# A two-round graph network with an edge MLP: the add of the shifted x in round two moves from GpSimd to VectorE

**Trace summary.** One profiled execution on the slowest core, in us unless ns is written; L12 is line 12 of the kernel. 1 busy time (PEld: TensorE's weight loads), 2 busy tenths in 40 slices (PEclk: granted clock), 3 DMA queues, 4 the chain that ended last, 5 costly groups with the idle time before them and its releaser, 6 DMA issues.

```text
span 2883.0 us, 53972 instructions
## 1 busy us (share of the span) xinstructions
PE 2100.9 (73%) x15433; PEld 1879.5 (65%) x15433; DVE 2332.1 (81%) x8137; ACT 2016.7 (70%) x5708; POOL 1785.3 (62%) x2717
## 2 busy tenths in 40 slices
PE   0200028999999886577777777788289999999988
PEld 0100028888889876467667676677168888887877
DVE  4999848888889784499999799899868787777665
ACT  0039966888888594476666566667488999988766
POOL 4025667777777726787676765664377776765540
PEclk9999999999999887778888788878589999999879
DMA  0059957888888665245544455444356665655443
GB/s 14 1 216 383 370 199 239 280 278 279 277 286 283 206 241 168 78 148 157 157 150 145 144 158 157 125 150 138 123 143 179 181 177 171 173 166 158 142 116 104
DMA packets 262164, 523.50 MB, mean 182 GB/s; under 512 B 101225, under 2 KB 102260, under 8 KB 261864
## 3 DMA queue, kind: packets, MB, share of 16 engines
q1 hardware_dynamic: 217325, 451.15, 45.9%
q0 software_dynamic: 43680, 68.58, 11.0%
q10 hardware_dynamic: 859, 0.23, 0.0%
HBM read 324.98 MB, written 194.81 MB: 180 GB/s over the span
## 4 chain that ended last, share of the span: by engine, by line
PE 37%; DVE 28%; POOL 13%; ACT 12%; issue 6%; DMA 3%; SPq 1%; POOLq 0%; ACTq 0%; DVEq 0%
PE ps L1263 17%; POOL got_f_ L702 12%; DVE hot_ L938 7%; ACT rows_f_ L1079 6%; PE ps L1298 6%; PE ps L1308 5%; PE ps L1248 4%; DVE stat_b_ L873 4%; PE ps L1279 3%; DVE stat_a_ L873 3%; DMA got_f_<-table,src_of 3%; DVE hot_p_ L767 2%; DVE y_f_ L1002 2%; DVE low_f_ L912 2%; ACT rows_f_ L1116 1%
## 5 line engine op out<-in xcount | busy, mean ns | idle before, releaser
L702 POOL DMA_INDIRECT got_f_<-table,src_of x1365 | 1448.7, 1061 | 703.7 <-issue 369.4
L1263 PE MATMUL ps<-hot_,high_f_ 128*96 128x304 f32 (+46 forms) x3750 | 1020.7, 309 | 303.5 <-DVE hot_ L938 300.7
L1263 PE MATMUL ps<-hot_,low_f_ 128*96 128x304 f32 (+46 forms) x3750 | 991.2, 303 | 0.0
L1263 PEld LDWEIGHTS ps<-hot_,high_f_ 128*96 128x96 f32 (+1 forms) x3750 | 684.0, 182 | 381.7 <-issue 215.7
L938 DVE TENSOR_SCALAR hot_<-node_at,dst_of 128x368 fp32r<-128x368 f32 (+33 forms) x1875 | 837.7, 486 | 37.8 <-PE ps L1263 36.1
L1263 PEld LDWEIGHTS ps<-hot_,low_f_ 128*96 128x96 f32 (+1 forms) x3750 | 687.1, 183 | 32.4 <-issue 0.2
L1104 ACT ACTIVATE y_f_<-ps,ds 128x96 f32<-128x96 f32 x1568 | 386.5, 372 | 247.8 <-POOL rows_f_ L689 174.0
L1092 ACT COPY z_f_<-ps 97x1024 f32<-97x1024 f32 (+2 forms) x294 | 300.5, 1022 | 193.7 <-PE ps L1263 192.9
L1248 PE MATMUL ps<-ident_f,in_f_ 128*97 128x128 f32 (+1 forms) x1568 | 223.3, 290 | 265.5 <-DMA in_f_<-table 265.5
L873 DVE BATCH_NORM_STATS2 stat_a_<-y_f_ 128x6 f32<-128x96 f32 x1952 | 383.9, 242 | 2.9 <-ACT y_f_ L1104 2.9
L1248 PEld LDWEIGHTS ps<-ident_f,in_f_ 128*97 128x97 f32 (+1 forms) x1568 | 195.8, 179 | 265.8 <-DMA in_f_<-table 265.8
(11 more groups left out here) (117 smaller groups left out, 2816.3 us busy)
## 6 DMA issues: line engine op xcount, KB each, us to landing
x_f_<-in_x SPq DMA_DIRECT2D x146, 384.0 KB, 5.4
table<-rows_f_ SPq DMA_DIRECT2D x98, 396.0 KB
in_f_<-table SPq DMA_DIRECT2D x98, 396.0 KB
table<-rows_f_ SPq DMA_DIRECT2D x98, 392.0 KB
in_f_<-table SPq DMA_DIRECT2D x98, 392.0 KB
table<-rows_f_ SPq DMA_DIRECT2D x98, 388.0 KB
in_f_<-table SPq DMA_DIRECT2D x98, 388.0 KB
skip<-x_f_ SPq DMA_DIRECT2D x97, 384.0 KB, 3.5
```

Of the source, the lines that this page charges most:

```text
L702: pool.indirect_dma_start(out=got_f[g][:, u * w:(u + 1) * w], out_offset=None, in_=table[:, :], in_offset=bass.IndirectOffsetOnAxis(ap=src ...
L1263: last = pe.matmul(acc[0:w, h, :].rearrange("m (s p) -> m s p", p=P)[:, :, p0:p0 + pw], part[:, u * wide_w:u * wide_w + w], hot_view(slot, ...
```

**Starting point.**

- median of three runs: 2889.8 us
- profiled execution: 2884.79 us, span 2883.0 us
- mean granted TensorE clock: 0.899 of full speed
- busy share of the span: TensorE 73%, VectorE 81%, ScalarE 70%, GpSimd 62%
- round one: about 400 to 1085 us
- round two: about 1085 to 2083 us
- round three: from about 2083 us to the end

**Computes.**

```python
def _layer(h, src, dst, norm, n_nodes, W, b, g, be):
    h = h @ W
    msg = h[src] * norm[:, None]
    h = jax.ops.segment_sum(msg, dst, num_segments=n_nodes) + b
    h = jnp.tanh(h)
    mu = jnp.mean(h, axis=-1, keepdims=True)
    var = jnp.mean(jnp.square(h - mu), axis=-1, keepdims=True)
    h = (h - mu) * jax.lax.rsqrt(var + LN_EPS)
    return h * g + be
...
h = jnp.maximum(_layernorm(x, axis=-1), 0.0)
x = x + gnn0(h)      # two _layer calls, self loops added, norm = deg^-1/2 of both ends
h = jnp.maximum(_layernorm(x, axis=-1), 0.0)
x = x + gnn1(h)      # relu(x[src] + edge_attr) summed by dst, then a two-layer MLP
```

**Change tried.** In round two VectorE adds x itself, right behind its multiplication by g, and takes the second statistics of the same block right behind the add, eight blocks back instead of eleven. The function `add_x` and its places between the gathers go. SyncE's stores of round two follow 14 blocks behind instead of 16, and its x loads come two blocks earlier in its order. VectorE's loop ends after nine extra steps instead of twelve.

```diff
-                lag = (9, 16)[layer]
+                lag = (9, 14)[layer]
...
-                    j = i + (2, -1)[layer]
+                    j = i + (2, 1)[layer]
...
-                added_n = 0
-
-                def add_x(i):
-                    k = i % X_RING
-                    pool.wait_ge(x_in_f[k], 16 * (len(range(k, BLOCKS, X_RING)) + i // X_RING + 1))
-                    if i % 4 == 0 and stored_before(2, i // 4):
-                        pool.wait_ge(stored[i // 4 % 3], stored_before(2, i // 4))
-                    pool.wait_ge(gained_f, i + 1)
-                    pool.tensor_tensor(row_slabs(i, D + 2)[:, :, 0:D], y_f[i % Y_RING][:, :, :], x_f[k][:, :, :], ALU.add
-                                       ).then_inc(summed_f, 1)
-
...
-                        if layer == 1 and b_layer == 1:
-                            while added_n < min(BLOCKS, plan.last_use[b_q] - 10):
-                                add_x(added_n)
-                                added_n += 1
...
-                if layer == 1:
-                    for i in range(added_n, BLOCKS):
-                        add_x(i)
...
-                for i in range(BLOCKS + (3 if layer == 0 else 12)):
+                for i in range(BLOCKS + (3 if layer == 0 else 9)):
...
                                           gain1_f[:, :].unsqueeze(1).to_broadcast([P, S, D]), ALU.mult
                                           ).then_inc(gained_f, 1)
                         tick()
-                    k = i - 11
-                    if layer == 1 and 0 <= k < BLOCKS:
-                        to = row_slabs(k, D + 2)
+                        j, to = k % X_RING, row_slabs(k, D + 2)
+                        dve.wait_ge(x_in_f[j], 16 * (len(range(j, BLOCKS, X_RING)) + k // X_RING + 1))
+                        if k % 4 == 0:
+                            batch_free(2, k // 4)
+                        dve.wait_ge(gained_f, k + 1)
+                        dve.tensor_tensor(to[:, :, 0:D], y_f[k % Y_RING][:, :, :], x_f[j][:, :, :], ALU.add
+                                          ).then_inc(summed_f, 1)
+                        tick()
                         dve.wait_ge(summed_f, k + 1)
                         at = moments(stat_b[k // 4 % 2], k, to[:, :, 0:D])
```

**Forecast.** VectorE was taken to bound round two: 830 us of work, 49 of remaining idle and 15 of new idle give 894 us, 104 less than 998. That predicts 2786 us for the kernel, range 2758 to 2835.

**Effect.** The kernel now needs 4.0% less time.

The changed kernel takes 2773.69 us (median of four runs, 2765.97 to 2776.51) against 2887.45 us before in the runs beside it: a ratio of 0.9601 with a 95% interval of 0.9576 to 0.9625, 113.8 us less.

The account below looks back on a forecast made before the run.

Parts of the forecast that it names:

- The stretching goes with the adds: Round two: VectorE's one-hots, multiplication, splits and layernorm chain run 138.1 us longer beside GpSimd's adds; all of it goes with them.
- the first rival: Round two: the stretching comes from GpSimd's gathers and stays, so the round takes 1032 us, 34 slower, about 2924; chance 3%.
- The add's price: Round two: 98 adds on VectorE cost 98 us including two waits per block on the instruction ahead; bounds 86 and 108.
- VectorE's work in the round: Round two: VectorE's 870.3 us, less 138.1 of stretching, plus 98 for the adds, gives 830 us.
- The idle time that stays: Round two: of VectorE's 127.7 us idle, 78.9 go and 48.8 stay, mostly (39.8) for high parts of gathered rows.
- the new idle time: Round two: at the shorter pace gathers and TensorE have less slack, adding 15 us of VectorE idle; bounds 0 and 80.7.
- The straight line between round one and round two: VectorE's wait for high parts, 120.5 us at 7.0 us a block and 39.8 at 10.2, would add 25 at 9.2.
- The bound passes on: Round two: gathers, casts and TensorE's uneven blocks bring 40 to 81 us new idle; gain 28 to 75, some 2838; 17%.
- The new add contends with the gathers: Round two: each VectorE add waits for a gather, 92 us come back, gain only 12, about 2878; chance 3%.
- The waits for x and for the stores: Round two: VectorE's add waits for loaded x and, every fourth block, stores of three batches back; both priced at nothing.
- TensorE isn't in the way: Round two: TensorE, busy for 712 us, would need 803 us at round one's share, under the forecast 894.
- The rule on a saturated VectorE: Skill advice to offload a saturated VectorE to ScalarE or GpSimd; by that alone round two becomes 1032 us.

**Why the prediction was right.**

*The stretching goes with the adds (138.1 us): right in place and size.* The one-hots were forecast near 266 and are 268.1, the chain's 21 groups near 165.4 and are 165.6, the multiplication near 91.8 and is 92.1. The run with adds that nobody waits for brings 140 us back. So the first rival, that the stretching is the gathers', is out.

*The add's price (98 us, bounds 86 and 108): right.* Without it VectorE is busy for 735.19 us instead of 828.69, so it takes 93.5 us of busy time; with 6.8 us of idle time before it and 1.9 before the second statistics that is 102. Leaving it out saved 95.7 us, and there the statistics still wait for the instruction just ahead, now the multiplication.

*VectorE's work in the round (830 us): near.* It is busy for 828.7 us, but the 830 has the add's two waits in it; with their 8.7 us of idle time it comes to 837.

*The idle time that stays (48.8) and the new idle time (15, bounds 0 and 80.7): the mis-sized term.* The idle time is 54.3 us in all, and 45.6 instead of 64 without the 8.7 that belong to the add (49 and 50 in the two later runs of the changed kernel). So no new idle time arose, where I had put 15. At the one-hots it rose by 2 us, and the wait for the high parts even fell, from 39.8 to 34.3. The straight line between round one and round two was the wrong measure, because it took the whole wait to go with the pace. The traces say otherwise: before, 30.2 of the 39.8 us fall in the first 55 us of the round, after it 28.5 of the 34.3 in the first 49, while the first rows are gathered. Behind that start the wait was 9.5 us and is 5.7, and it is still 9.8 in the run without the add, at 8.1 us a block; round one, at 7.0, has 84.6 us of it behind its first 55 us. Round one also has heavier DMA (260 GB/s against 161 in the changed round two); which of the two makes its wait no run separates. This is the step that I trusted least. By it the round was forecast 18 us too long, by VectorE's work 7 us too short, and the difference is the 11 us by which it came out shorter (883 for 894): the forecast lies a little closer than its terms.

*The bound passes on (the second rival): it did not.* VectorE is busy for 593.92 of the 610 us in the middle, and an add more or less on it moves the round by 81 and 94 us.

*The new add contends with the gathers (the third rival): wrong.* It takes 959 ns on average between 1300 and 1700 us, among gathers, and 959 again in the last 16 blocks, after 1860 us, where GpSimd has no gather left. (In the order with the statistics between, where it doesn't wait for the instruction just ahead, it takes 940.)

*The waits for x and for the stores, priced at nothing: right.* The add's idle time is 6.8 us, all told, near what the wait for the multiplication comes to (0.10 us in the block shown, in 55 blocks). The waits for x and for the stores show no row.

*TensorE isn't in the way: right.* It is busy for 697 of 883 us and still waits 122.8 us for one-hots.

*The rule on a saturated VectorE (the Trainium skill, "Perfetto Trace Analysis", Optimizing Scalar/DVE Operations).* To count the add only as work put on the bound, with nothing taken off it, gives 1032 us for the round. The run in which GpSimd keeps adding while VectorE has the moved add as well is that case, and its round takes 1026. With GpSimd's adds gone it takes 883. This agrees with the second half of that section, the shared port, though no row shows the port itself.

**What to carry to other kernels.**

Before work is moved from a saturated VectorE to GpSimd, or back, set the same VectorE instructions against a stage in which GpSimd runs something else: if they are longer beside GpSimd's elementwise work, that difference is part of the price of the work, and here it was larger (138 us) than doing the work on VectorE itself (94 us, 102 with its two waits). Busy time is not work: an engine that shows 94% busy can be held up inside its instructions. In a chain of long dependent instructions on the bounding engine, put independent work of the neighbouring block in between (15 us here).

**What the runs showed that I had not expected.**

A memset of 752 ns on GpSimd, which reads nothing, still lengthened the one-hots (460 to 509 ns in the mean), which have one tile as their input, and not the two-input step (179 ns). And the stretching does not shrink when the adds move elsewhere in GpSimd's order: 870.3 and 866.9 us of VectorE's busy time for two orders, with different instructions struck. Nor did VectorE's wait for the gathers grow with its pace as I had thought, down to 8.1 us a block: most of it is the start of the round, some 30 us before and after.
